# Attention and channel mix on one core: TensorE's heads and projections paired by slot parity, weighted sums one slot later

## The chip, the cores and the metric

The kernel runs on one core of a Trainium2 chip. The metric is the device time of one launch in microseconds (us), the median of three executions. TensorE is called PE here, VectorE DVE, ScalarE ACT, GpSimd POOL and the queue that issues the DMAs SP.

## What is computed

64 sequences of 256 tokens with 512 features pass two residual blocks. The change touches the first alone.

```python
q = layernorm(x) @ Wq.T + bq ; k = ctx @ Wk.T + bk ; v = ctx @ Wv.T + bv      # 16 heads of 32
attn = softmax(q @ k.T / sqrt(32))                                           # per sequence and head, 256 x 256
x = x + tanh(g_xattn) * ((attn @ v) @ Wo.T + bo)
# second block, from layernorm(x): xr, xk mix each token with the one before it
x = x + tanh(g_ffn) * sigmoid(xr @ W_r) * (square(relu(xk @ W_k)) @ W_v)
```

## The kernel before, in words

The attention pass is written as one queue of instructions for each engine, held together by semaphores that the code waits on by hand. Nothing reorders: an instruction whose semaphore is not there holds all that is behind it on its engine. Each engine runs the same outer loop of steps `s`, and each step has 16 slots `k`. In step `s` four sequences are in work at once:

- sequence `s`: `transpose_x` (slots 1 and 3), `keys` (four quarters, slots 0 to 3), `queries` (slots 8 to 11);
- sequence `s-1`: `values` (slots 4 to 7), `scores`, the row-wise scores of a head from which DVE takes the row maxima (`maximum`);
- sequence `s-2`: `scores_t`, the transposed scores of head `k` in slot `k`, which ACT turns into exponentials twice (`exp_hi`, `exp`), POOL into a low half (`probs_rest`), and `weighted`, the product with the values, `LAG` slots later;
- sequence `s-3`: the last `LAG` heads' `weighted`, `transpose_o` (slots 5 and 7), `output` (slots 12 to 15).

The products of a head (`weighted`, `scores_t`, `scores`) have f16 operands. Projections and transposes have f32 ones; a projection is three products, high by high, low by high and high by low. A quarter of `keys` or `queries` is 12 matmuls of 256 columns, one of `values` or `output` 6 of 512.

`scores` of the 16 heads of a sequence are spread by `SCORE_SLOTS = (0, 1, 2, 2, 1, 2, 1, 2, 1, 2, 1, 1)`: no head in slot 0, one in slot 1, two in slots 2 and 3, and so on. Their results go to two PSUM banks in turn, so `scores` of head `u` waits for DVE's `maximum` of head `u-2`. `scores_t` has two banks as well and waits for ACT's `exp` of head `u-2`. `weighted` has two banks, each for two heads, which DVE's `normalise` empties in the odd slots.

Projections and transposes share the two banks `acc[0]` and `acc[1]`. The transposes of slots 1 and 5 write `acc[1]`, those of slots 3 and 7 `acc[0]`. Each result is read by ACT (the high half: `transposed_hi`, `output_hi`) and then DVE (the low half: `transposed_lo`, `output_lo`), and only then is the bank free. So `keys` of slot 2 waits for `xt_lo` of slot 1's transposes, `values` of slot 4 for that of slot 3's, `values` of slot 6 and `queries` of slot 8 for `ot_lo` of the transposes of slots 5 and 7.

DVE's order in a slot is: the low half of a transpose (odd slots 1 to 7), of a projection (`projected_lo`, `values_2`, even slots), the `maximum` of each head whose scores are made in this slot, `normalise` (odd slots), and what else is due (in slot 7 the small `units` and `context_scale`, in slot 9 `context_maximum`). ACT's is: the high half of a projection, `exp_hi`, the high half of a transpose, `exp`; at the end of slot 15 it normalises the next `x`.

Of the kernel before, what the change touches and what calls it, by code (L numbers as in the profile page):

```python
# [34 lines left out]
def attention_pass(nc, psum, early, eye_sb, minus_half, mix_weights, x, ctx_t, g, wq_t, bq, wk_t, bk, wv_t, bv,  # L35
# [6 lines left out]
    H = D // HD  # L42
# [16 lines left out]
    TINY = 1e-30  # L59
    FOLD = 32  # L60
    HALVES = 4
    LAG = 3
    EXPONENT = 0x7F800000
    PAIRS = C // 2
    HP = H // PAIRS
# [5 lines left out]
    with ExitStack() as scope:  # L71
# [178 lines left out]
        def has(n):  # L250
            return 0 <= n < B
# [49 lines left out]
        def scored(n, k):  # L301

            slots = FIRST_SCORE_SLOTS if n == 1 else SCORE_SLOTS
            return range(sum(slots[:k]), sum(slots[:k + 1])) if has(n - 1) and k < len(slots) else range(0)

        def o_chunk(n, c):
            return o_first[n % 2] if c == 0 else o_rest[c - 1]
# [596 lines left out]
        def _(pe):  # L904
            def scores_t(b, n, u):
                if n <= 1 and u == 0:
                    pe.wait_ge(minus_rows, 2)
                if u == 0:
                    pe.wait_ge(max_stacked, DMA_INC * (b + 1))
                if n > 0 or u >= 2:  # L910
                    pe.wait_ge(probs_ready, H * b + u - 1)
                for t in range(T):
                    last = nc.tensor.matmul(st_bank[u % 2][:, t * S:(t + 1) * S],  # L913
                                            k_stack[n % 2][0:SROWS, u, t * P:(t + 1) * P],
                                            q_stack[n % 2][0:SROWS, u, :], start=True, stop=True)
                last.then_inc(st_psum, 1)

            def weighted(b, n, u):
                grp = u // HG
                if n == 0 and u == 0:  # L920
                    pe.wait_ge(bias_ready, 2)
                if u == 0:
                    pe.wait_ge(v_ready, 2 * b + 2)
                if u % HG == 0 and (n > 0 or grp >= 2):
                    pe.wait_ge(o_ready, G * b + grp - 1)
                pe.wait_ge(probs_lo_ready, H * b + u + 1)
                for j in range(T):
                    at = ((u % HG) * T + j) * VW
                    out = pv_bank[grp % 2][:, at:at + VW]
                    upper = pv_bank[grp % 2][:, at + HD:at + VW]  # L930
                    cols = slice(j * P, (j + 1) * P)


                    v = [v_sb[n % 2][:, t, u, :] for t in range(T)]
                    nc.tensor.matmul(out, probs_hi[u % HALVES][:, 0, cols], v[0], start=True, stop=False)  # L935
                    nc.tensor.matmul(upper, probs_lo[u % HALVES][:, 0, cols], v[0][:, HD:VW], start=False, stop=False)  # L936
                    nc.tensor.matmul(upper, probs_lo[u % HALVES][:, 1, cols], v[1][:, HD:VW], start=False, stop=False)  # L937
                    last = nc.tensor.matmul(out, probs_hi[u % HALVES][:, 1, cols], v[1], start=False, stop=True)  # L938
                last.then_inc(pv_psum, 1)

            def scores(b, n, u):
                if u == 0:
                    pe.wait_ge(k_stacked[0], STACK * (b + 1))
                    pe.wait_ge(q_stacked[0], STACK * (b + 1))
                    pe.wait_ge(ctx_top_ready, b + 3 if has(n + 2) else B)
                    if n > 0:
                        pe.wait_ge(max_copied, b)
                elif u == H // 2:
                    pe.wait_ge(k_stacked[1], STACK * (b + 1))
                    pe.wait_ge(q_stacked[1], STACK * (b + 1))  # L950
                if n > 0 or u >= 2:
                    pe.wait_ge(max_ready, H * b + u - 1)
                for j in range(T):
                    last = nc.tensor.matmul(s_bank[u % 2][:, j * S:(j + 1) * S],  # L954
                                            q_stack[n % 2][0:KROWS, u, j * P:(j + 1) * P],
                                            k_stack[n % 2][0:KROWS, u, :], start=True, stop=True)
                last.then_inc(s_psum, 1)
# [6 lines left out]
            def transpose_x(s, n, j):  # L964
                if j == 0:
                    if has(n - 4):
                        pe.wait_ge(x1_ready, 2 * (s - 4) + 2)
                    elif n >= 1:
                        pe.wait_ge(q_lo_ready, 2 * s)
                else:  # L970
                    pe.wait_ge(k_lo_ready, 2 * s + 1)
                pe.wait_ge(xn_ready, 2 * s + j + 1)
                for c in range(C):
                    last = nc.tensor.transpose(acc[1 - j][:, c * P:(c + 1) * P], x_sb[j][:, c * P:(c + 1) * P],
                                               eye_sb[:, :])
                last.then_inc(xt_psum, 1)
# [75 lines left out]
            def transpose_o(s, n, j):  # L1052

                if j == 0:
                    if has(n):
                        pe.wait_ge(k_lo_ready, 2 * s + 2)
                    elif has(n - 4):
                        pe.wait_ge(x1_ready, 2 * (s - 4) + 2)
                    pe.wait_ge(o_ready, G * (s - 2))
                elif has(n - 1):  # L1060
                    pe.wait_ge(v_ready, 2 * s - 1)
                elif has(n - 4):
                    pe.wait_ge(x1_ready, 2 * (s - 4) + 1)
                for c in range(C):
                    last = nc.tensor.transpose(acc[1 - j][:, c * P:(c + 1) * P], o_chunk(n - 3, c)[:, j, :, :].rearrange("p h d -> p (h d)"),
                                               eye_sb[:, :])
                last.then_inc(ot_psum, 1)
# [16 lines left out]
            def spread_context(b):  # L1084
                pe.wait_ge(cmax_ready, b + 1)
                nc.tensor.matmul(s_bank[0][:, P:P + FOLD], cmax[:, 0:1].to_broadcast([P, P]), fold[:, :],
                                 start=True, stop=True).then_inc(cmax_psum, 1)

            def spread_bounds(first):
# [4 lines left out]
                                            eye_sb[:, :], start=True, stop=True)  # L1094
                last.then_inc(top_psum, 1)

            def step(s, n):
                if n == -1:
                    pe.wait_ge(fold_ready, 1)
                    spread_context(0)  # L1100
                    spread_bounds(True)
                for k in range(H):
                    if (n, k) == (0, 3):
                        spread_bounds(False)
                    if n == 2 and k == 0:
                        for half in range(2):
                            keys(s, n, 0, half)
                    if k < LAG and has(n - 3):
                        weighted(s - 3, n - 3, H - LAG + k)
                    if k >= LAG and has(n - 2):  # L1110
                        weighted(s - 2, n - 2, k - LAG)
                    if has(n - 2):
                        scores_t(s - 2, n - 2, k)
                    now = scored(n, k)
                    if k in (1, 3) and has(n):
                        transpose_x(s, n, k // 2)
                    if k in (5, 7) and has(n - 3):
                        transpose_o(s, n, (k - 5) // 2)
                    for u in now[:1]:
                        scores(s - 1, n - 1, u)  # L1120
                    if k < 4 and has(n) and not (n == 2 and k < 2):
                        keys(s, n, k // 2, k % 2)
                    if 4 <= k < 8 and has(n - 1):
                        values(s, n, (k - 4) // 2, k % 2)
                    if 8 <= k < 12 and has(n):
                        queries(s, n, (k - 8) // 2, k % 2)
                    if k >= 12 and has(n - 3):
                        output(s, n, (k - 12) // 2, k % 2)
                    for u in now[1:]:
                        scores(s - 1, n - 1, u)  # L1130
                    if k == 12 and has(n - 1):
                        maxima(s - 1, n - 1)
                    if k == 12 and has(n + 2):
                        if not has(n - 1):
                            pe.wait_ge(ctx_top_ready, s + 2)
                        spread_context(s + 2)
                    if n == 1 and k in (2, 6):
                        output_bias(k)
# [14 lines left out]
            pe.wait_ge(consts, 5)  # L1153
            pe.wait_ge(biases_in, 3 * DMA_INC)
            run(pe, step)


# [599 lines left out]
```

## Time and profile before

| | |
|---|---|
| median of three executions | 3558.35 us (3557.15 to 3561.58) |
| the profiled execution | 3561.89 us, its span 3560.1 us |
| granted clock of PE over the span | 0.987 |
| busy: PE, PE's weight loads, DVE, ACT, POOL | 97%, 82%, 78%, 73%, 47% |
| attention pass | up to about 2400 us |
| channel mix pass | from about 2430 us to the end |

Busy time is the union of an engine's instructions. The ends of matmuls are modelled and overlap the next matmul, so what a matmul costs is read from its start to the next one's start. The same holds in a smaller measure for DVE and ACT, whose instructions overlap by up to 0.1 us when they follow at once.

### The profile page before, as it was taken

How to read it: one execution, taken by the hardware profiler on the slowest of the kernel's cores; microseconds unless marked ns; L12 is line 12 of the kernel's file. 1: busy time of each engine (PE TensorE's matmuls, PEld its weight loads, DVE VectorE, ACT ScalarE, POOL GpSimd, SP SyncE). 2: the span in 40 equal slices, each digit the busy share in tenths (PEclk: the TensorE clock that was granted, in tenths of full speed). 3: DMA queues.
4: the chain of work that ended last, by engine and by line, in shares of the span. 5: the costliest groups of instructions: out<-in, count | busy, mean ns of one | idle time of the engine just before them, and what ended most of it. 6: DMA issues, size and time to landing. Idle time of an engine off the chain costs nothing. (4 is left out here: it accounts for less than half of the span.)

```text
span 3560.1 us, 87586 instructions
## 1 busy us (share of the span) xinstructions
PE 3442.4 (97%) x28948; PEld 2927.6 (82%) x28948; DVE 2773.9 (78%) x6123; ACT 2611.2 (73%) x4556; POOL 1684.4 (47%) x1450
## 2 busy tenths in 40 slices
PE   5999999999999999999999999977999999999999
PEld 4788888888888888888888888856888888888888
DVE  6788888888888888888888888856777777777776
ACT  2788788878788888888888888766666666666664
POOL 1566665666666666666666666660212121212111
PEclk9999999999999999999999999978999999999999
DMA  4444444444444444445353545331212111111120
GB/s 132 123 125 140 126 137 126 137 127 136 130 131 134 127 139 123 143 118 148 114 152 114 147 118 143 106 105 49 72 47 71 47 71 47 71 47 71 47 71 36
DMA packets 412463, 377.95 MB, mean 106 GB/s; under 512 B 31857, under 2 KB 326897, under 8 KB 412402
## 3 DMA queue, kind: packets, MB, share of 16 engines
q1 hardware_dynamic: 412402, 377.16, 35.7%
q8 instruction: 36, 0.59, 0.1%
q14 instruction: 25, 0.20, 0.0%
HBM read 242.30 MB, written 134.22 MB: 106 GB/s over the span
## 5 line engine op out<-in xcount | busy, mean ns | idle before, releaser
L434 POOL TENSOR_TENSOR probs_lo<-probs,probs_hi 128x512 f16<-128x512 f32 x1024 | 1220.9, 1197 | 819.0 <-ACT probs L495 818.7
L488 ACT ACTIVATE probs_hi<-bank,exp_scale 128x512 f16<-128x512 f32 x1024 | 704.9, 688 | 287.0 <-PE bank L913 277.8
L495 ACT ACTIVATE probs<-bank,exp_scale 128x512 f32<-128x512 f32 x1024 | 707.5, 691 | 0.7 <-POOL probs_lo L434 0.7
L811 DVE TENSOR_REDUCE row_max<-bank 128x2 f32<-128x512 f32 x1024 | 666.7, 681 | 13.6 <-PE bank L954 10.8
L1308 POOL TENSOR_TENSOR tanh_r<-tanh_r,y_sb 128x512 f32<-128x512 f32 x128 | 174.1, 1391 | 867.6 <-DVE tanh_r L1537 867.6
L954 PE MATMUL bank<-k_stack,q_stack 96*128 96x256 f16 x2048 | 397.2, 275 | 7.0 <-DVE row_max L811 5.9
L913 PE MATMUL bank<-q_stack,k_stack 97*128 97x256 f16 x2048 | 394.5, 274 | 1.5 <-ACT probs L495 1.5
L935 PE MATMUL bank<-v_sb,probs_hi 128*128 128x65 f16 x2048 | 321.3, 197 | 12.3 <-POOL probs_lo L434 4.9
L984 PE MATMUL bank<-ctx_hi,wk_hi 128*128 128x256 f32 x1024 | 312.3, 305 | 17.2 <-DVE ctx_lo L719 15.4
L984 PE MATMUL bank<-xn_hi,wq_hi 128*128 128x256 f32 x1024 | 310.3, 303 | 0.1
L938 PE MATMUL bank<-v_sb,probs_hi 128*128 128x65 f16 x2048 | 309.8, 191 | 0.0
L936 PE MATMUL bank<-v_sb,probs_lo 128*128 128x33 f16 x2048 | 300.2, 181 | 0.0
L935 PEld LDWEIGHTS bank<-v_sb,probs_hi 128*128 128x128 f16 x2048 | 197.3, 96 | 121.4 <-issue 66.2
L937 PE MATMUL bank<-v_sb,probs_lo 128*128 128x33 f16 x2048 | 296.2, 178 | 0.0
L985 PE MATMUL bank<-xn_lo,wq_hi 128*128 128x256 f32 x1024 | 289.8, 283 | 0.0
L985 PE MATMUL bank<-ctx_lo,wk_hi 128*128 128x256 f32 x1024 | 289.3, 283 | 0.0
L986 PE MATMUL bank<-ctx_hi,wk_lo 128*128 128x256 f32 x1024 | 288.6, 282 | 0.0
L1647 PE MATMUL bank<-fr_hi,mr_hi 128*128 128x256 f32 x896 | 264.1, 295 | 25.1 <-DVE mr_lo L1500 14.6
L986 PE MATMUL bank<-xn_hi,wq_lo 128*128 128x256 f32 x1024 | 288.0, 281 | 0.0
L1326 ACT ACTIVATE kact<-bank 128x512 f32<-128x512 f32 x128 | 74.5, 582 | 264.1 <-PE bank L1608 264.0
L788 DVE TENSOR_TENSOR xn_lo<-bank,xn_hi 128x512 fp32r<-128x512 f32 x128 | 88.5, 692 | 220.3 <-ACT xn_hi L503 220.3
L1647 PE MATMUL bank<-fr_hi,mr_lo 128*128 128x256 f32 x896 | 253.1, 282 | 0.0
(177 smaller groups left out, 10976.8 us busy)
## 6 DMA issues: line engine op xcount, KB each, us to landing
k_stack<-parts_dram SPq DMA_DIRECT2D x384, 128.0 KB, 2.9
q_stack<-parts_dram SPq DMA_DIRECT2D x384, 128.0 KB, 2.9
ctx_raw<-in_ctx_t SPq DMA_DIRECT2D x64, 512.0 KB, 4.9
x_sb<-in_x SPq DMA_DIRECT2D x128, 256.0 KB, 3.3
parts_dram<-parts_k SPq DMA_DIRECT2D x128, 256.0 KB, 3.1
parts_dram<-parts_q SPq DMA_DIRECT2D x128, 256.0 KB, 2.5
res<-in_x SPq DMA_DIRECT2D x128, 256.0 KB, 2.8
x_dram<-res SPq DMA_DIRECT2D x128, 256.0 KB, 3.0
```

The lines of the kernel that those rows point to most:

```text
L434: nc.gpsimd.tensor_tensor(probs_lo[u % HALVES][:, :, :], probs[u % 2][:, :, :], probs_hi[u % HALVES][:, :, :], ALU.subtract).then_inc(prob ...
L488: nc.scalar.activation(probs_hi[u % HALVES][:, :, :].rearrange("p a t -> p (a t)"), st_bank[u % 2][:, :], ACT.Exp, scale=exp_scale[:, n % ...
L495: nc.scalar.activation(probs[u % 2][:, :, :].rearrange("p a t -> p (a t)"), st_bank[u % 2][:, :], ACT.Exp, scale=exp_scale[:, n % 2:n % 2 ...
L811: nc.vector.tensor_reduce(row_max[:, u, :], s_bank[u % 2][:, :].rearrange("p (j t) -> p j t", j=T), AX.X, ALU.max).then_inc(max_ready, 1)
L913: last = nc.tensor.matmul(st_bank[u % 2][:, t * S:(t + 1) * S], k_stack[n % 2][0:SROWS, u, t * P:(t + 1) * P], q_stack[n % 2][0:SROWS, u, ...
L935: nc.tensor.matmul(out, probs_hi[u % HALVES][:, 0, cols], v[0], start=True, stop=False)
L938: last = nc.tensor.matmul(out, probs_hi[u % HALVES][:, 1, cols], v[1], start=False, stop=True)
L954: last = nc.tensor.matmul(s_bank[u % 2][:, j * S:(j + 1) * S], q_stack[n % 2][0:KROWS, u, j * P:(j + 1) * P], k_stack[n % 2][0:KROWS, u, : ...
L984: nc.tensor.matmul(out, w_hi[w][:, i, cols], act_hi[:, i, :], start=(i == 0), stop=False)
L985: nc.tensor.matmul(out, w_hi[w][:, i, cols], act_lo[:, i, :], start=False, stop=False)
L986: last = nc.tensor.matmul(out, w_lo[w][:, i, cols], act_hi[:, i, :], start=False, stop=(i == C - 1))
L1647: last = nc.tensor.matmul(bank[:, j, :], left, right["r"][:, RIGHT[i], f, :], start=(fresh and j == f == k == 0), stop=(j == f == 1 and k ...
```

## The change

`LAG` becomes 4. On PE, the products of heads of a slot (`weighted`, `scores_t` and all `scores`) are gathered in one function, transposes and projections in another. In an odd slot the heads come first, in an even slot the projections. Two things follow in the text: the transposes of slots 1, 3, 5 and 7 stand behind the slot's `scores`, no longer in front of the first of them; and where a slot has two `scores`, both stand together, where before the second stood behind the projection. Nothing changes on ACT, POOL and SP, nor on DVE.

```diff
-    LAG = 3
+    LAG = 4
...
+            def heads(s, n, k):
+                if k < LAG and has(n - 3):
+                    weighted(s - 3, n - 3, H - LAG + k)
+                if k >= LAG and has(n - 2):
+                    weighted(s - 2, n - 2, k - LAG)
+                if has(n - 2):
+                    scores_t(s - 2, n - 2, k)
+                for u in scored(n, k):
+                    scores(s - 1, n - 1, u)
+
+            def projections(s, n, k):
+                if k in (1, 3) and has(n):
+                    transpose_x(s, n, k // 2)
+                if k in (5, 7) and has(n - 3):
+                    transpose_o(s, n, (k - 5) // 2)
+                if k < 4 and has(n) and not (n == 2 and k < 2):
+                    keys(s, n, k // 2, k % 2)
...
-                    if k < LAG and has(n - 3):
-                        weighted(s - 3, n - 3, H - LAG + k)
-                    if k >= LAG and has(n - 2):
-                        weighted(s - 2, n - 2, k - LAG)
-                    if has(n - 2):
-                        scores_t(s - 2, n - 2, k)
-                    now = scored(n, k)
-                    if k in (1, 3) and has(n):
-                        transpose_x(s, n, k // 2)
-                    if k in (5, 7) and has(n - 3):
-                        transpose_o(s, n, (k - 5) // 2)
-                    for u in now[:1]:
-                        scores(s - 1, n - 1, u)
...
-                    for u in now[1:]:
-                        scores(s - 1, n - 1, u)
+                    if k % 2:
+                        heads(s, n, k)
+                        projections(s, n, k)
+                    else:
+                        projections(s, n, k)
+                        heads(s, n, k)
```

The order on PE over a step, with P for a projection's quarter, w for `weighted`, t for `scores_t`, s for `scores` and x for a transpose:

```
slot     0     1      2     3      4     5      6     7      8     9     10    11   12..15
before   wtP   wtxsP  wtsPs wtxsPs wtsP  wtxsPs wtsP  wtxsPs wtsP  wtsPs wtsP  wtsP wtP each
after    Pwt   wtsxP  Pwtss wtssxP Pwts  wtssxP Pwts  wtssxP Pwts  wtssP Pwts  wtsP Pwt wtP Pwt wtP
```

## Rows read from the trace of the kernel before

**Rows 1.** Busy time in one stretch: window, length, each engine's busy us, clock, DMA.

```profile
1000.00:1500.00 500.00, 499.84 (x4935) 423.96 (x4935) 413.44 (x1003) 403.60 (x712) 318.26 (x280) 1.00 0.46 132
```

**Rows 2.** Timeline of PE: start, length, instruction; `maxima` of two steps, 58 steps apart.

```profile
197.90 0.27 PE L961 MATMUL bank<-eye_sb,row_max 128*32 128x128 f32 x1
...
2278.09 0.27 PE L961 MATMUL bank<-eye_sb,row_max 128*32 128x128 f32 x1
```

**Rows 3.** Timeline of PE, slots 1 and 2.

```profile
994.88 0.60 PE L974 MATMUL bank<-eye_sb,x_sb 128*128 128x128 f32 x4
995.32 0.38 PE L954 MATMUL bank<-k_stack,q_stack 96*128 96x256 f16 x2
...
996.96 0.20 PE L935 MATMUL bank<-v_sb,probs_hi 128*128 128x65 f16 x1
...
997.41 0.38 PE L954 MATMUL bank<-k_stack,q_stack 96*128 96x256 f16 x2
997.75 0.39 PE L984 MATMUL bank<-ctx_hi,wk_hi 128*128 128x256 f32 x1
```

**Rows 4.** Timeline of PE, slots 7 to 9.

```profile
1009.59 0.38 PE L913 MATMUL bank<-q_stack,k_stack 97*128 97x256 f16 x2
...
1010.24 0.38 PE L954 MATMUL bank<-k_stack,q_stack 96*128 96x256 f16 x2
...
1011.87 0.39 PE L954 MATMUL bank<-k_stack,q_stack 96*128 96x256 f16 x2
...
1012.32 0.38 PE L913 MATMUL bank<-q_stack,k_stack 97*128 97x256 f16 x2
1012.71 0.39 PE L954 MATMUL bank<-k_stack,q_stack 96*128 96x256 f16 x2
...
1014.38 0.20 PE L935 MATMUL bank<-v_sb,probs_hi 128*128 128x65 f16 x1
...
1016.49 0.39 PE L954 MATMUL bank<-k_stack,q_stack 96*128 96x256 f16 x2
```

**Rows 5.** Timeline of ACT, slots 15 to 1 and slot 7; idle time and releaser in brackets.

```profile
993.24 1.52 ACT L542 ACTIVATE x_sb<-x_sb,centre_a,rstd_a 128x512 f32<-128x512 f32 x2 [0.57 <-DVE centre_a L827]
994.66 0.67 ACT L488 ACTIVATE probs_hi<-bank,exp_scale 128x512 f16<-128x512 f32 x1
...
996.38 0.60 ACT L503 ACTIVATE xn_hi<-bank 128x512 fp32r<-128x512 f32 x1
...
1010.01 0.69 ACT L488 ACTIVATE probs_hi<-bank,exp_scale 128x512 f16<-128x512 f32 x1 [0.97 <-PE bank L913]
1010.59 0.68 ACT L549 ACTIVATE o_hi<-bank,o_unit 128x512 fp32r<-128x512 f32 x1
```

**Rows 6.** Timeline of DVE, slots 1 and 2, then 7 to 9.

```profile
997.00 0.69 DVE L788 TENSOR_TENSOR xn_lo<-bank,xn_hi 128x512 fp32r<-128x512 f32 x1 [3.02 <-ACT xn_hi L503]
...
998.95 0.86 DVE L795 SCALAR_TENSOR_TENSOR parts_k<-bank,bk_scaled,parts_k 128x256 f16<-128x256 f32 x2
999.73 1.28 DVE L811 TENSOR_REDUCE row_max<-bank 128x2 f32<-128x512 f32 x2
...
1011.30 0.75 DVE L802 SCALAR_TENSOR_TENSOR o_lo<-bank,o_unit,o_hi 128x512 fp32r<-128x512 f32 x1 [1.12 <-ACT o_hi L549]
1011.97 1.28 DVE L811 TENSOR_REDUCE row_max<-bank 128x2 f32<-128x512 f32 x2
1013.17 0.17 DVE L766 RECIPROCAL inv_sum<-bank 128x4 f32<-128x4 f32 x1
...
1015.03 0.67 DVE L782 TENSOR_TENSOR v_sb<-bank,v_sb 128x512 f16<-128x512 f32 x1
1015.62 1.99 DVE L811 TENSOR_REDUCE row_max<-bank 128x2 f32<-128x512 f32 x3
```

**Rows 7.** Costliest groups, from the page: instruction xcount, busy us, mean ns, idle before.

```profile
L985 PE MATMUL bank<-ctx_lo,wk_hi 128*128 128x256 f32 x1024 | 289.3, 283 | 0.0
```

**Rows 8.** Busy time of PE alone in one early stretch: window, length, busy, clock, DMA.

```profile
120.00:140.00 20.00, 16.75 (x176) 0.83 0.58 131
```

More of the change, by code:

```diff
@@ L1095, in spread_bounds @@
                 last.then_inc(top_psum, 1)
+            def heads(s, n, k):
[14 more added lines that the diff above has]
+                    keys(s, n, k // 2, k % 2)
+                if 4 <= k < 8 and has(n - 1):
+                    values(s, n, (k - 4) // 2, k % 2)
+                if 8 <= k < 12 and has(n):
+                    queries(s, n, (k - 8) // 2, k % 2)
+                if k >= 12 and has(n - 3):
+                    output(s, n, (k - 12) // 2, k % 2)
             def step(s, n):
@@ L1107, in step @@
                             keys(s, n, 0, half)
-                    if k < LAG and has(n - 3):
-                        weighted(s - 3, n - 3, H - LAG + k)
-                    if k >= LAG and has(n - 2):
-                        weighted(s - 2, n - 2, k - LAG)
-                    if has(n - 2):
-                        scores_t(s - 2, n - 2, k)
-                    now = scored(n, k)
-                    if k in (1, 3) and has(n):
-                        transpose_x(s, n, k // 2)
-                    if k in (5, 7) and has(n - 3):
-                        transpose_o(s, n, (k - 5) // 2)
-                    for u in now[:1]:
-                        scores(s - 1, n - 1, u)
[L1121 to L1128, printed above, removed]
-                    for u in now[1:]:
-                        scores(s - 1, n - 1, u)
+                    if k % 2:
[4 more added lines that the diff above has]
+                        heads(s, n, k)
                     if k == 12 and has(n - 1):
```

## The prediction

> **What bounds the kernel now.** I read the page's busy shares first, then the busy time in a stretch of the attention pass, then the timelines of PE, ACT and DVE over one step. In the stretch PE is busy 499.84 of 500 us at a granted clock of 1.00, DVE 413, ACT 404, POOL 318 [rows 1]. So attention is bound by PE's order of work, and every wait that PE takes on is added to the time in full, unless it takes the place of another. One step lasts (2278.09 - 197.90)/58 = 35.87 us [rows 2]. Of the steps, 61 (3 to 63) have all four sequences in work.
>
> PE's prices, start to start. A transpose group 995.32 - 994.88 = 0.44. A `weighted` with the `scores_t` behind it 997.41 - 996.96 = 0.45; a `scores` with the `weighted` behind it 1012.32 - 1011.87 = 0.45 [rows 3, 4]. A pair of f16 matmuls of 256 columns is 0.22, so `weighted` is 0.23. A quarter of `keys` is 996.96 - 995.32 - 0.22 = 1.42 here; I take 1.38, the least seen in the pass, which makes the waits longer by 0.04 at most. A quarter of `values` is 1011.87 - 1010.24 - 0.22 = 1.41 (taken as 1.39, `output` the same), one of `queries` 1016.49 - 1014.38 - 0.45 - 0.22 = 1.44 [rows 3, 4].
>
> PE already waits a little: `keys` of slot 2 starts 0.34 behind the `scores` in front of it and not 0.14, so 0.20, until DVE's low half ends at 997.69 [rows 3, 6]. `scores` of slot 8 starts 0.39 behind `scores_t` and not 0.22, so 0.17 [rows 4]; slot 6 has one like it. With about 0.1 at slot 3's transposes (an estimate from the same timeline) this is 0.64 a step.
>
> **The change part by part.** *What it saves.* Sixteen times a step PE goes from projections back to heads; afterwards eight times. `weighted` and `scores_t` behind a projection take 0.45, and `scores` and `weighted` behind each other also 0.45 [rows 3, 4], so the crossing costs between 0 and 0.02. At 0.015 the eight are worth 0.12 a step, 7 us in all. There's no more to win from fewer changes of operand type: in front of a projection nothing is seen either.
>
> *LAG.* `weighted` of head k-4 stands in front of `scores_t` of head k in the same slot. ACT's `exp_hi` of head k waits for both, and the second is later anyway: 0. The probabilities have a slot more to become ready: 0. DVE's `normalise` now reads heads that PE has made in its own slot. It matters in slot 15 alone, where DVE is idle otherwise: the centre for the next `x` would be there about when PE starts slot 0, and ACT reaches it 0.7 later: 0, and if that cover is gone, some tenths a step. No DMA is moved, and the waits of SP (stacks, saves, maxima) have over 3 us of room by the order above.
>
> *What it adds: waits of PE.* Projections now follow in pairs (slots 1 and 2, 3 and 4, and so on), so between the transposes of an odd slot and the projection that needs their bank there is one quarter, where before there were one quarter and a slot's heads. And heads follow in pairs, with three or four `scores` almost in a row, against two banks that DVE empties in 0.60 to 0.68 each. I walk through one step. Time 0 is the start of slot 0's `keys`. Prices of the others: ACT starts `exp_hi` 0.42 behind the start of `scores_t` (1010.01 - 1009.59), so 0.20 behind the end of the pair; I take that 0.20 for everything that follows PE. ACT's pace is 0.59 (1010.59 - 1010.01 is 0.58), the pair that normalises `x` 1.42 [rows 4, 5]. From ACT's high half to DVE's low half it is 0.62 for `x` (996.38 to 997.00) and 0.71 for `o` (1010.59 to 1011.30). From DVE's start to PE it is 0.75 (997.00 to 997.75), and for `o_lo` 0.81 (0.75 and the same 0.06). From `maximum` to `scores` it is 0.74 (1011.97 to 1012.71) [rows 3 to 6]. DVE's pace: `maximum` 0.60, `xn_lo` 0.61, `o_lo` 0.67, `projected_lo` 0.78, `normalise` 0.73, the same with the small work of slot 7 1.86, `values_2` 0.60 [rows 6]. A projection that has waited takes 0.10 more: its first matmul shows 0.39 where one in a row shows 0.28 [rows 3, 7].
>
> - Slot 2, `keys`: ACT normalises `x` from 0.72 to 2.14, then has two `exp_hi` and one `exp` (3.91), the high half; DVE 4.53; PE may go on at 5.28. It is there at 4.31 (`keys` 1.38, twice `weighted` and `scores_t`, `scores`, transposes, `keys` 1.38). Wait 0.97.
> - Slots 2 and 3, four `scores` (heads 1 to 4): made at 7.21 and 7.43; head 3 needs head 1's maximum, begun 7.63, so 8.37 against 8.10: 0.27. Head 4: 8.97 against 8.59: 0.38.
> - Slot 4, `values`: transposes at 9.19, ACT 9.82, DVE 10.44, PE 11.19 against 11.00: 0.19.
> - Slot 5, `scores` of head 7: DVE comes from that low half with two maxima, `normalise` and `projected_lo` to head 5's maximum at 13.76, so 14.50 against 14.02: 0.48.
> - Slot 6, `values`: transposes 14.72, ACT 15.35, DVE 16.06, PE 16.87 against 16.54: 0.33.
> - Slot 7, head 10: DVE has two maxima, `normalise`, `values_2` in front of head 8's maximum at 19.26, so 20.00 against 19.70: 0.30.
> - Slot 8, `queries`: transposes 20.22, DVE 21.56, PE 22.37 against 22.04: 0.33.
> - Slot 9, head 13: behind `o_lo` at 21.56 DVE has two maxima, 1.86, `values_2` and then head 11's maximum at 25.89, so 26.63. PE is there at 25.26, since it has only `queries` and two slots' heads in between: 1.37. Before, this `scores` stood behind slot 9's `queries`, at 1016.49, and head 11's maximum was begun at 1015.62 [rows 4, 6]: it was just covered.
>
> From slot 10 on I find no wait: one `scores` a slot, banks free 2 us ahead. The sum is 4.62, with four times 0.10 it is 5.02. The old waits (0.64) are at the same places and go: a step is 35.87 - 0.64 - 0.12 + 5.02 = 40.13, so 4.26 more. 61 steps give 260 us; the steps at either end, which have some of the waits, I put at 6 (two or three steps at half of it). On the profiled execution (3561.9, which is 3.5 above the median) this is 3828, against the median 3824. I say 3825.
>
> The bounds of the nine waits: 0.05 on each price moves them by about 0.1 each, so 0.9 a step or 55 us either way. Should DVE and ACT be slower where they run beside each other, they grow.
>
> One rule of the Trainium skill bears on the 0.10. The trace shows the first matmul behind a wait 0.11 longer than one in a row [rows 3, 7]. "TensorE: Matmul & The Clock Gate", section "Step-by-step: what each phase is for", has weight loads pulled ahead of matmuls in flight while matmuls stay in order; if a load were also had ahead of a wait, the four waits would cost no refill and the time be 24 us less, 3800. The row speaks against it.
>
> **The rivals.** *Only the transposes wait* (0.08). The `scores` find their bank free since PE, held at the projections, gives DVE time. Then 0.97 + 0.19 + 0.33 + 0.33 + 0.40 = 2.22, less 0.76, is 1.46 a step: 89 us, 3648. For it: DVE has 17% to spare [rows 1]. Against: the order on DVE puts the maxima behind the very low halves that PE waits for.
>
> *The clock falls* (0.10). With 4.6 of 40.1 us idle, in lumps of up to 1.4, PE is busy 88%. In a window of 20 us early on in which PE was busy 84% and idle in lumps, the granted clock was 0.83, so part of it ran at 1.2 GHz and not 2.4 [rows 8]. That is 3.4 us lost in the window. Once a step, with some 1.4 taken back from the waits, it would be 2 us a step, 122 in all: 3947. Against: the waits are short and most of them stand alone. The same page, section "A second HAM failure mode: psum-queue depth-cycling", tells of a kernel whose short idle times between groups of matmuls made the clock swing; the rows so far show falls only where PE is idle more than here.
>
> *It gets faster* (0.04). The mechanism is the place where heads and projections meet: if the chain from transposes over ACT and DVE to the next projection fits behind one quarter, no wait is added, the old ones go, and 0.12 + 0.64 = 0.76 a step is won: 3558 - 46 = 3512. It decides at a chain of 0.20 + 0.62 + 0.75 = 1.57 for `x` and 0.20 + 0.71 + 0.81 = 1.72 for `o`, without any queue, against a quarter of 1.38 or 1.39. The chain is longer even so, and the case needs the `scores` to be covered too. If the waits stayed as they are, 7 us would be won, 3551, which is hardly told from no change.
>
> **How the numbers follow.** The forecast has 0.78. Its own range is 3765 to 3885. To hold 8 in 10 over all, with prices that I know to 0.05 and two rivals on either side, I take 3730 to 3930. A difference of 0.2%, 7 us, is about what a measurement of this kernel tells from none. Slower by more has 0.96, within it 0.01, faster 0.03.
>
> **What would show it.** A step of about 40.1 us between two `maxima`; PE at 87 to 89% busy in 1000 to 1500; idle time in front of `keys` in slot 2 released by `xn_lo`, of `values` and `queries` in slots 6 and 8 by `o_lo`, near 1.0 and 0.3; and the longest wait, 1.4, in front of slot 9's second `scores`, released by `row_max`. The channel mix must be unchanged at some 1130 us. If slot 9 waits less than 0.5, my order on DVE is wrong; if the granted clock is under 0.97 in that stretch, it was the clock; if PE is 99% busy and the step under 35.9, the third rival is right.

## The result and the profile after

The changed kernel takes 3810.16 us in the median (3804.48 to 3810.79, four executions) against 3558.85 us for the one before. The ratio is 1.0702, 95% interval 1.0683 to 1.0720. The forecast was 3825 us.

The profiled execution took 3804.48 us, its span 3802.7. First the busy time of the same stretch of attention as in [rows 1], in the same columns:

```profile
1000.00:1500.00 500.00, 461.09 (x4428) 385.55 (x4424) 373.20 (x896) 360.93 (x637) 283.40 (x251) 1.00 0.41 120
```

PE is busy 461.09 of 500 us where it had 499.84. The prediction had 87 to 89% and this is 92%. The granted clock is still 1.00. Every engine does less in the same time, none more: nothing has become a new bound by its load, and what grew is PE's idle time. Two `maxima` that are 58 steps apart, as in [rows 2], from PE's timeline (start, length, instruction):

```profile
198.18 0.27 PE L961 MATMUL bank<-eye_sb,row_max 128*32 128x128 f32 x1
...
2524.24 0.27 PE L961 MATMUL bank<-eye_sb,row_max 128*32 128x128 f32 x1
```

A step lasts (2524.24 - 198.18)/58 = 40.10 us, where it lasted 35.87. The difference, 4.24, over 58 steps is 246 us: all of the 242.6 by which the two spans differ, and 3 us come back outside these steps. The channel mix is unchanged: from its first product with `W_r` to the end 1128 us before, 1127 after. Now who waits for whom, in ten steps of each kernel. The columns are who waited, for what, us in total, times, longest. Before (1000 to 1359):

```profile
DVE xn_lo L788 <- ACT xn_hi L503: 33.4, 20, 3.0
DVE o_lo L802 <- ACT o_hi L549: 21.0, 20, 1.1
...
PEld bank L954 <- DVE row_max L811: 5.6, 20, 0.3
```

And after (1000 to 1401):

```profile
DVE xn_lo L788 <- ACT xn_hi L503: 40.9, 20, 2.6
DVE o_lo L802 <- ACT o_hi L549: 33.7, 20, 1.7
...
PEld bank L954 <- DVE row_max L811: 33.1, 50, 1.5
...
PEld bank L984 <- DVE xn_lo L788: 9.3, 10, 0.9
...
PEld bank L1026 <- DVE o_lo L802: 6.8, 10, 0.7
...
PEld bank L984 <- DVE o_lo L802: 3.0, 5, 0.6
...
PEld bank L1026 <- DVE xn_lo L788: 2.3, 10, 0.2
```

L954 is `scores`, L984 a product of `keys` or `queries`, L1026 one of `values`. The idle time of the weight loads in front of `scores` has grown sixfold, and five times a step instead of two; `values` and `queries` have become waiters for the low halves, and `keys` waits for one longer. `queries` is listed five times in ten steps only; the other five stand in the same view under "issue". Those waits one by one, from the timeline of PE's weight loads over one step (start, length, instruction, in brackets the idle time before it and what ended it):

```profile
1131.51 0.19 PEld L984 LDWEIGHTS bank<-ctx_hi,wk_hi 128*128 128x128 f32 x1 [0.91 <-DVE xn_lo L788]
1134.63 0.11 PEld L954 LDWEIGHTS bank<-k_stack,q_stack 96*128 96x128 f16 x2 [0.39 <-DVE row_max L811]
1135.22 0.11 PEld L954 LDWEIGHTS bank<-k_stack,q_stack 96*128 96x128 f16 x2 [0.49 <-DVE row_max L811]
1137.47 0.19 PEld L1026 LDWEIGHTS bank<-wv_hi,ctx_hi 128*128 128x128 f32 x1 [0.20 <-DVE xn_lo L788]
...
1140.78 0.11 PEld L954 LDWEIGHTS bank<-k_stack,q_stack 96*128 96x128 f16 x2 [0.58 <-DVE row_max L811]
1143.26 0.19 PEld L1026 LDWEIGHTS bank<-wv_hi,ctx_hi 128*128 128x128 f32 x1 [0.68 <-DVE o_lo L802]
...
1148.78 0.19 PEld L984 LDWEIGHTS bank<-xn_hi,wq_hi 128*128 128x128 f32 x1 [0.62 <-DVE o_lo L802]
1152.99 0.11 PEld L954 LDWEIGHTS bank<-k_stack,q_stack 96*128 96x128 f16 x2 [1.46 <-DVE row_max L811]
```

Weight loads run somewhat ahead of their matmuls, so their idle time overstates a wait. The loss is the start of the instruction less the start it has in a row with its forerunner. By this, as the mean over 59 steps, with the forecast behind it:

| place | wait | forecast |
|---|---|---|
| slot 2, `keys` | 0.90 | 0.97 |
| slot 3, first `scores` | 0.28 | 0.27 |
| slot 3, second `scores` | 0.37 | 0.38 |
| slot 4, `values` | 0.19 | 0.19 |
| slot 5, second `scores` | 0.47 | 0.48 |
| slot 6, `values` | 0.41 | 0.33 |
| slot 7, second `scores` (0.40 from pair to pair less 0.11) | 0.29 | 0.30 |
| slot 8, `queries` (0.34 in one half of the steps, 0.42 in the other) | 0.38 | 0.33 |
| slot 9, second `scores` | 1.32 | 1.37 |
| sum | 4.61 | 4.62 |

DVE in slots 7 to 9 shows why the last is the longest. It is the timeline of DVE, to be read beside [rows 6]:

```profile
1147.98 0.75 DVE L802 SCALAR_TENSOR_TENSOR o_lo<-bank,o_unit,o_hi 128x512 fp32r<-128x512 f32 x1 [1.65 <-ACT o_hi L549]
1148.64 1.28 DVE L811 TENSOR_REDUCE row_max<-bank 128x2 f32<-128x512 f32 x2
1149.84 0.17 DVE L766 RECIPROCAL inv_sum<-bank 128x4 f32<-128x4 f32 x1
...
1151.65 0.69 DVE L782 TENSOR_TENSOR v_sb<-bank,v_sb 128x512 f16<-128x512 f32 x1
1152.26 1.88 DVE L811 TENSOR_REDUCE row_max<-bank 128x2 f32<-128x512 f32 x3
```

DVE stands idle for 1.65 us in front of `o_lo`, although the `scores` of slot 7 are made (from 1145.87 to 1146.62), since their maxima are written behind it. Then it has 4.3 us of work to the maximum that PE needs (begun 1152.26), and from the start of slot 8's `queries`, 0.8 after `o_lo`'s, PE brings 2.9 us of its own.

### The profile page after: what moved, and what is told of

It is laid out like the page before. It is cut to its first block and busy times, and to the rows that moved or that the text cites. A ratio compares the mean times of both kernels' runs of the same rounds, so it can differ in the third digit from the quotient of the medians.

```text
span 3802.7 us, 87586 instructions
## 1 busy us (share of the span) xinstructions
PE 3501.9 (92%) x28948; PEld 2950.7 (78%) x28948; DVE 2796.4 (74%) x6123; ACT 2608.6 (69%) x4556; POOL 1671.5 (44%) x1450
## 5 line engine op out<-in xcount | busy, mean ns | idle before, releaser
L434 POOL TENSOR_TENSOR probs_lo<-probs,probs_hi 128x512 f16<-128x512 f32 x1024 | 1206.3, 1181 | 1091.8 <-ACT probs L495 1087.6
L954 PE MATMUL bank<-k_stack,q_stack 96*128 96x256 f16 x2048 | 384.0, 274 | 123.0 <-DVE row_max L811 107.7
L984 PE MATMUL bank<-ctx_hi,wk_hi 128*128 128x256 f32 x1024 | 306.0, 299 | 63.4 <-DVE xn_lo L788 47.1
L954 PEld LDWEIGHTS bank<-k_stack,q_stack 96*128 96x128 f16 x2048 | 171.6, 97 | 233.6 <-DVE row_max L811 214.4
L984 PE MATMUL bank<-xn_hi,wq_hi 128*128 128x256 f32 x1024 | 305.4, 298 | 13.4 <-DVE o_lo L802 13.3
L984 PEld LDWEIGHTS bank<-ctx_hi,wk_hi 128*128 128x128 f32 x1024 | 195.1, 191 | 79.0 <-DVE xn_lo L788 59.6
```

The lines of the kernel that those rows point to most:

```text
L434: nc.gpsimd.tensor_tensor(probs_lo[u % HALVES][:, :, :], probs[u % 2][:, :, :], probs_hi[u % HALVES][:, :, :], ALU.subtract).then_inc(prob ...
L984: nc.tensor.matmul(out, w_hi[w][:, i, cols], act_hi[:, i, :], start=(i == 0), stop=False)
```

## The experiments

In each kernel only the lines shown differ from the one named. Steps are taken between `maxima` 58 steps apart, as above. The theory is the prediction's: each engine works its queue in order, PE loses at the nine places and nowhere else. The rivals say that the lag takes part, that the waits of one kind only stand in for the other's, or that distance on PE alone counts.

**The lag alone.** On the kernel before:

```diff
-    LAG = 3
+    LAG = 4
```

> The kernel before with LAG = 4 and nothing else. My theory: the lag costs nothing and gives nothing (weighted waits for nothing new, and exp_hi waits for scores_t anyway), so 3559 within 4 us and a step of 35.87. Rival, the later weighted sums hold DVE's normalise or ACT's exp_hi and through them PE: 3580 or more.

Measured: 3553.32 us (3548.87 to 3556.46), ratio 0.9982 (0.9973 to 0.9992). The step is 35.88. So the lag costs nothing in a step, as forecast, but it gives some 6 us outside the steady steps, which I hadn't seen: to the first `maxima` it takes 84.2 and not 86.6 us, and from the last one to the channel mix's first product with `W_r` 85.1 and not 88.4. The clock may have a share in this: over the span it is 0.989 and not 0.987.

**The pairs alone.** On the changed kernel:

```diff
-    LAG = 4
+    LAG = 3
```

> The changed kernel with LAG back at 3. My theory: the paired order is all of the loss, so 3810 within 6 us, the step 40.1, the nine waits unchanged. Rival: part of the loss is the lag, then it is faster than 3795.

Measured: 3815.14 us (3813.41 to 3817.87), ratio 1.0718 (1.0701 to 1.0736), step 40.11 as with the lag of 4. The paired order is the whole loss. The waits did not stay the same, though. The weight loads in slots 1 and 2, in the timeline:

```profile
1131.25 0.10 PEld L935 LDWEIGHTS bank<-v_sb,probs_hi 128*128 128x128 f16 x1 [0.61 <-POOL probs_lo L434]
1134.16 0.19 PEld L984 LDWEIGHTS bank<-ctx_hi,wk_hi 128*128 128x128 f32 x1 [0.32 <-DVE xn_lo L788]
```

With the lag of 3 `weighted` of slot 1 waits for POOL, and `keys` of slot 2 waits less in its place: the step has the same length, so the end of the chain over ACT is where it was. The lag of 4 takes the wait in slot 1 away, but its gain is swallowed by the next wait.

**The second scores behind the projection again**, on the changed kernel:

```diff
-                for u in scored(n, k):
+                for u in scored(n, k)[:1 if k % 2 else None]:
                     scores(s - 1, n - 1, u)
...
                         projections(s, n, k)
+                        for u in scored(n, k)[1:]:
+                            scores(s - 1, n - 1, u)
                     else:
```

> The changed kernel, but in odd slots the second scores stands behind the projection again. My theory (in-order queues, two banks of scores): the waits in front of slot 3's and 7's second scores and the 1.33 of slot 9 go, slot 3's first (0.27) stays, that of values in slot 4 goes; those of slots 6 and 8 grow to 0.56, since ACT is then what is late. Sum of waits and refills 2.7 and not 5.0: 3810 - 61 x 2.36 + 4 = 3670. Rival, PE waits for transposes and the maxima's waits only take their place: 3780 or more. Rival, all waits come from the scores: 3600 or less.

Measured: 3700.16 us (3696.95 to 3702.5), ratio 1.0392 (1.0375 to 1.0410), step 38.33. Both rivals fall, and the size is 30 us off. The timeline of the weight loads over one step, the waits whose releaser the trace names:

```profile
1090.36 0.19 PEld L984 LDWEIGHTS bank<-ctx_hi,wk_hi 128*128 128x128 f32 x1 [1.17 <-DVE xn_lo L788]
1093.47 0.11 PEld L954 LDWEIGHTS bank<-k_stack,q_stack 96*128 96x128 f16 x2 [0.40 <-DVE row_max L811]
1101.13 0.19 PEld L1026 LDWEIGHTS bank<-wv_hi,ctx_hi 128*128 128x128 f32 x1 [0.63 <-DVE o_lo L802]
1106.55 0.19 PEld L984 LDWEIGHTS bank<-xn_hi,wq_hi 128*128 128x128 f32 x1 [0.63 <-DVE o_lo L802]
```

The four waits of the theory are there and the other five are gone. So 110 of the 251 us are lost since the two `scores` of a slot stand together. What is over: slot 2's is 1.16 and not 0.97, and one of 0.23 has come in front of slot 0's `keys`. With the refill of slot 0 that is 0.5 a step, the missing 30 us. Both come from slots 13 to 15, which in the forecast had no share; the section on the hardware has what the traces show there.

**The transposes in front of the heads**, on the changed kernel:

```diff
+                    if k in (1, 3) and has(n):
+                        transpose_x(s, n, k // 2)
+                    if k in (5, 7) and has(n - 3):
+                        transpose_o(s, n, (k - 5) // 2)
                     if k % 2:
                         heads(s, n, k)
                         projections(s, n, k)      # without the transposes
```

> The changed kernel, but in slots 1, 3, 5 and 7 the transposes stand in front of the slot's heads. My theory: ACT's exp_hi of the slot stands in front of the high half on ACT and is tied to scores_t, which now comes 0.43 later, and the transposes of slots 5 and 7 now wait for the bank (0.47 and 0.29); waits and refills 4.8 and not 5.0: 3796, within 12. Rival, only the distance on PE between the transposes and the next projection counts, so 0.67 us or more of heads cover four waits: 3810 - 61 x 1.2 = 3737 or less.

Measured: 3803.09 us (3801.76 to 3807.79), ratio 1.0686 (1.0668 to 1.0704), step 40.04. Moving the four transposes 0.67 us and more ahead of the projections behind them wins 7 us where the rival has 73. In the timeline of the weight loads the waits have changed hands:

```profile
1139.47 0.14 PEld L1065 LDWEIGHTS bank<-eye_sb,o_first 128*128 128x128 f32 x1 [0.65 <-DVE parts_k L795]
1142.72 0.19 PEld L1026 LDWEIGHTS bank<-wv_hi,ctx_hi 128*128 128x128 f32 x1 [0.73 <-DVE o_lo L802]
1145.25 0.14 PEld L1065 LDWEIGHTS bank<-eye_sb,o_first 128*128 128x128 f32 x1 [0.47 <-DVE v_sb L782]
```

The transposes of slots 5 and 7 now wait for the bank, by 0.53 and 0.36 on PE, and the low half behind them isn't earlier. Those of slot 1 wait too, 0.24 that I hadn't expected and for which the trace names no releaser, and `keys` of slot 2 waits 0.61 and not 0.90.

**The maxima first on DVE.** The changed kernel with PE's order untouched; in DVE's loop:

```diff
+                    if k in (1, 3, 5, 7):
+                        for u in scored(n, k):
+                            maximum(s - 1, n - 1, u)
                     if k in (1, 3) and has(n):
                         transposed_lo(s, k // 2)
...
-                    for u in scored(n, k):
-                        maximum(s - 1, n - 1, u)
+                    if k not in (1, 3, 5, 7):
+                        for u in scored(n, k):
+                            maximum(s - 1, n - 1, u)
```

> The changed kernel, PE's order untouched; on DVE, in slots 1, 3, 5 and 7, the maxima of the slot stand in front of the low half of the transposes. My theory: slot 9's wait of 1.33 is DVE's order (two maxima standing behind o_lo), and falls to the 0.27 that two banks cost by themselves; slot 5's falls from 0.48 to 0.27, the others stay. Waits and refills 3.7 and not 5.0, 1.34 less a step: 3810 - 82 = 3728. Rival, PE makes three or four scores in a row faster than DVE can reduce them, whatever its order: then the waits of scores stay and the time is above 3790.

Measured: 3731.59 us (3729.79 to 3733.11), ratio 1.0485 (1.0469 to 1.0501), step 38.89. Who waits for whom, ten steps (1000 to 1389), `scores` being L958 here:

```profile
PEld bank L958 <- DVE row_max L811: 20.8, 50, 0.5
PEld bank L988 <- DVE xn_lo L788: 9.3, 10, 0.9
PEld bank L1030 <- DVE o_lo L802: 6.8, 10, 0.7
```

The longest wait of `scores` falls from 1.5 to 0.5, their sum from 33.1 to 20.8; the waits for the low halves are those of before this edit to the tenth. Slot 9's is 0.28 now (0.39 from pair to pair less 0.11), slot 5's too. So 1.04 of its 1.32 was DVE's order, and 0.28 is what two banks cost.

**The high half first on ACT.** The changed kernel; in ACT's loop:

```diff
+                    if k == 1 and has(n):
+                        transposed_hi(s, n, 0)
                     if has(n - 2):
                         exp_hi(s - 2, n - 2, k)
-                    if k in (1, 3) and has(n):
-                        transposed_hi(s, n, k // 2)
+                    if k == 3 and has(n):
+                        transposed_hi(s, n, 1)
```

> The changed kernel, on ACT in slot 1 the high half of the transposes in front of exp_hi. My theory: the 0.90 in front of slot 2's keys is ACT's queue (normalising, three exponentials, then the high half); one exponential less in front is 0.59: 3810 - 36 = 3774. Rival, what counts is the one quarter of keys between transposes and the next projection: the wait stays, 3800 or more.

Measured: 3773.39 us (3769.59 to 3775.93), ratio 1.0607 (1.0593 to 1.0622), step 39.55. Slot 2's wait is 0.32. What held PE there was an exponential too many in front of the high half on ACT, and only the rest is that one quarter of `keys` is too short a cover.

**The way back: the same two orders in the kernel before.** There DVE is idle for 1.0 and 1.1 us in front of `o_lo` [rows 6] while the first `scores` of slots 5 and 7 are ready.

```diff
+                    if k in (5, 7):
+                        for u in scored(n, k)[:1]:
+                            maximum(s - 1, n - 1, u)
                     if k in (1, 3) and has(n):
                         transposed_lo(s, k // 2)
...
-                    for u in scored(n, k):
+                    for u in scored(n, k)[1 if k in (5, 7) else 0:]:
                         maximum(s - 1, n - 1, u)
```

> The kernel before (LAG 3, its own order on PE); on DVE, in slots 5 and 7, the maximum of the slot's first scores stands in front of o_lo, where DVE is idle for 1.0 and 1.1 us. My theory: the two waits of PE (0.16 in slot 6, 0.17 in slot 8) go and nothing new comes: 61 x 0.33 = 20 less, 3539. Rival, o_lo comes later and PE waits for it instead: 3555 or more.

Measured: 3534.70 us (3533.41 to 3537.02), ratio 0.9933 (0.9919 to 0.9946), step 35.50: 0.36 less, against 0.33.

**The pairs where I had found no wait.** The kernel before with that order on DVE and LAG 4; on PE `projections` then `heads` in slots 0, 10, 12 and 14, `heads` then `projections` in 11, 13 and 15, the old order elsewhere.

```diff
+                    if k in (10, 12, 14, 0):
+                        projections(s, n, k)
+                        heads(s, n, k)
+                    elif k in (11, 13, 15):
+                        heads(s, n, k)
+                        projections(s, n, k)
+                    else:
                         ...
```

> The same order on DVE as before_first_maximum, LAG 4, and the paired order on PE in slots 10 to 15 and 0 alone, where the walk finds no wait. 7 us less from the lag and 3 from three or four crossings fewer: 3530. Rival, the pairs bring waits there too (slot 0's context or slot 14's bank): above 3539.

Measured: 3566.40 us (3563.40 to 3572.02), ratio 1.0024 (1.0015 to 1.0033), step 36.19. The rival is right: 0.22 in front of slot 0's `keys`, and 0.56 in front of slot 2's. I had been wrong that those slots are free.

**The same with the high half first on ACT** (the edit above).

> pairs_where_covered, and on ACT in slot 1 the high half of the transposes stands in front of exp_hi. If ACT's queue is what keeps PE at keys in slot 2, its wait of 0.2 goes: 12 us less, 3518. If exp_hi comes too late for it in turn, no gain.

Measured: 3534.30 us (3533.49 to 3536.39), ratio 0.9931 (0.9918 to 0.9945), step 35.64. Slot 2's wait is gone, and it gave 32 us instead of 12, since it had been 0.56 and not 0.2.

**No pairs at all.** The old order on PE throughout, LAG 4, the first maximum and the high half in front as above.

> PE's order of before throughout, LAG 4, on DVE the first maximum of slots 5 and 7 in front of o_lo, on ACT in slot 1 the high half in front of exp_hi. If the waits that pairs_where_covered added (0.22 in front of slot 0's keys, 0.4 more in front of slot 2's) come from pairing slots 14, 15 and 0, this one has neither: step 35.50 - 0.2 = 35.3, 3535 - 6 - 12 = 3517. If they come from the lag or from ACT's order, 3530 or more.

Measured: 3516.15 us (3515.41 to 3521.62), ratio 0.9889 (0.9874 to 0.9904), step 35.34. This beats both kernels, by 1.1% and 7.7%. Its busy time in the stretch:

```profile
1000.00:1500.00 500.00, 500.00 (x5011) 433.98 (x5008) 423.57 (x1020) 409.91 (x724) 323.92 (x284) 1.00 0.46 133
```

PE is never idle there. What is left of waits in a step is 0.08 at slot 5's transposes and at most 0.02 at any other place.

**Pairs in slots 10 to 13 alone**, on top of that.

> lag4_maximum_hi_first with the paired order on PE in slots 10 to 13 alone: two to three crossings fewer a step, 0.04 x 61 = 2 us less than it, 3515. A difference of 2 us may not show; if a crossing costs more than I put it at, it would be 3510 or less; if pairs bring a wait even here, 3525 or more.

Measured: 3531.39 us (3529.92 to 3535.74), ratio 0.9931 (0.9918 to 0.9945), step 35.60. Even these two pairs of slots lose 15 us: waits of 0.24 in front of slot 2's `keys` and of some 0.1 at slot 3's transposes are back.

## Where the prediction was right and where it missed

*The bound and PE's prices.* PE alone sets the time: the step is its work plus its waits, before (35.87) and after (40.10, forecast 40.13). The work priced from [rows 3, 4] holds.

*The saving.* Eight crossings at 0.015 are 0.12. With 4.61 of waits, 0.40 of refill and 0.64 of old waits gone, the sum is 35.87 - 0.64 - 0.12 + 5.01 = 40.12 against 40.10. This fits 0.12, but other terms are known to some 0.05 only. The traces show the crossing itself: in both kernels the way from a projection's last matmul to the `scores_t` behind it takes 0.01 to 0.02 more than the parts take in a row. No run shows the saving alone, since each pair that was tried brought a wait larger than it.

*The waits.* The sum agrees to 0.01, in part by luck: slots 2 and 9 are 0.07 and 0.05 less, slots 6 and 8 are 0.08 and 0.05 more, and these cancel. That the two largest waits stood in the order on ACT and DVE was shown by changing that order alone: 1.04 off slot 9's and 0.58 off slot 2's.

*The refill.* In the changed kernel the first `values` matmul behind a wait takes 0.34 to the next one where it takes 0.23 in a row, that of `keys` 0.22 and not 0.12, that of `queries` 0.21 and not 0.12: 0.09 to 0.11 each. Rows of PE's timeline, the first two from the changed kernel behind the wait of slot 2, the last two from the kernel before, slot 1, where nothing waits:

```profile
1131.51 0.39 PE L984 MATMUL bank<-ctx_hi,wk_hi 128*128 128x256 f32 x1 [0.70 <-DVE xn_lo L788]
1131.74 0.28 PE L985 MATMUL bank<-ctx_lo,wk_hi 128*128 128x256 f32 x1
...
995.46 0.36 PE L984 MATMUL bank<-ctx_hi,wk_hi 128*128 128x256 f32 x1
995.66 0.28 PE L985 MATMUL bank<-ctx_lo,wk_hi 128*128 128x256 f32 x1
```

The last two show that the prediction read its 0.10 from a comparison that doesn't carry it. A first matmul behind heads is long without any wait (0.36, and 0.20 to the next), so most of the difference in [rows 3, 7] is no refill. That the size came out is luck: in pairs, the projection that waits stands behind another one, where 0.12 is the price in a row.

The weight load does not run ahead of a wait: that of L984 begins at 1131.51 as its matmul does. By the Trainium skill's "TensorE: Matmul & The Clock Gate", "Step-by-step: what each phase is for", weight loads are pulled ahead of matmuls in flight. That one is also had ahead of a wait is not seen here.

*The steps that missed.* By the profiled executions the forecast was 266 us more and 243 was measured, by the medians 251. The 58 steps are 246 of that, forecast 247. All else was forecast at 19, three more full steps and "the steps at either end, which have some of the waits" at 6; it was -3. To the first `maxima` it took 80.9 us and not 86.6, from the last one to the channel mix's first product with `W_r` 84.0 and not 88.4, and the steps in between at either end took about 8 more. "The lag: 0" is a part of this: it gives 5 to 6 us outside the steady steps, by the two runs that change it alone. The granted clock is another, which the sum left out, and may overlap the first: over the span it is 0.987 before and 0.991 after. From that I estimate 46 us of full clock missing before (0.013 of 3560) and 34 after (0.009 of 3803), all at the ends, since it is 1.00 in the steady steps of both. How the rest is shared out, no run shows. A sign missed too: PE was to be 87 to 89% busy and was 92%. The prediction took each wait for idle time in full, but a matmul's modelled end lies some 0.16 behind the next one's start (0.28 long, 0.12 apart), so nine waits show 1.5 us less idle a step. A last step was wrong and did no harm: that slots 12 to 15 and 0 have cover to spare. The runs with pairs there show 0.2 to 0.6 of wait from them. In the changed kernel there was none in slot 0, and slot 2's was already set by ACT.

*The rivals.* "Only the transposes wait" falls with the table: the five waits of `scores` make 2.75 of the 4.61. "The clock falls" does not happen in steady work: the granted clock is 1.00 with waits of up to 1.3 us in every step. The Trainium skill's "TensorE: Matmul & The Clock Gate", "A second HAM failure mode: psum-queue depth-cycling", tells of a kernel whose short idle times made the clock swing; with nine waits a step this trace shows no such swing. "It gets faster" would need the waits covered, and they aren't.

## What to carry to other kernels

When an engine is busy all the time, the order of its queue is also the cover for every chain that runs over the other engines and back. Before two blocks are brought together, write down for each semaphore how much work stands between its cause and its waiter, and price the chain with the queues it passes through. Here 0.12 us a step was won and 4.4 lost. The cheaper gain lay on the other engines: an instruction that is ready but written behind one that waits, as DVE's maxima behind `o_lo`, was worth 24 us by moving a loop, and one exponential on ACT about 12 more, by difference: with the lag it took the kernel from 3534.70 to 3516.15, and the lag alone gives 6.

## What the runs showed of the hardware

DVE and POOL hold each other up in some pairs of instructions. In `pairs_10_to_13`, slots 13 to 15, the timeline of both:

```profile
1012.63 0.74 DVE L721 SCALAR_TENSOR_TENSOR ctx_lo<-ctx_raw,ctx_scale,ctx_hi 128x512 fp32r<-128x512 f32 x1
1012.79 1.15 POOL L459 TENSOR_TENSOR rstd_a<-var_eps_a,minus_half 128x2 f32<-128x2 f32 x1
1013.89 1.74 DVE L721 SCALAR_TENSOR_TENSOR ctx_lo<-ctx_raw,ctx_scale,ctx_hi 128x512 fp32r<-128x512 f32 x1
1013.91 1.16 POOL L434 TENSOR_TENSOR probs_lo<-probs,probs_hi 128x512 f16<-128x512 f32 x1
...
1016.28 0.51 DVE L829 SCALAR_TENSOR_TENSOR centre_a<-mean_var_a,rstd_a 128x2 f32<-128x2 f32 x1
```

And in `lag4_maximum_hi_first`, the same slots:

```profile
1006.51 0.74 DVE L721 SCALAR_TENSOR_TENSOR ctx_lo<-ctx_raw,ctx_scale,ctx_hi 128x512 fp32r<-128x512 f32 x1
1006.57 1.71 POOL L434 TENSOR_TENSOR probs_lo<-probs,probs_hi 128x512 f16<-128x512 f32 x1
1007.77 1.05 DVE L721 SCALAR_TENSOR_TENSOR ctx_lo<-ctx_raw,ctx_scale,ctx_hi 128x512 fp32r<-128x512 f32 x1
...
1009.48 0.51 DVE L829 SCALAR_TENSOR_TENSOR centre_a<-mean_var_a,rstd_a 128x2 f32<-128x2 f32 x1
```

The same `ctx_lo` takes 0.74, 1.05 or 1.74 us, and `probs_lo` 1.16 or 1.71. Where `probs_lo` starts as `ctx_lo` is under way, it is the one that takes longer, by 0.55; where it is under way itself or they start together, `ctx_lo` is held, here by up to 1.0. The ends tell more than the lengths. The held `ctx_lo` ends 0.54 and 0.56 behind the end of `probs_lo` (1008.82 behind 1008.28, 1015.63 behind 1015.07), and the held `probs_lo` 1.03 behind the end of `ctx_lo` (1008.28 behind 1007.25), however long they have overlapped. This looks like one of them holding something that both need until it is done; what it is no run shows.

The second `ctx_lo` stands in front of the centre of the next `x` on DVE. In `pairs_10_to_13`, `pairs_where_covered`, `pairs_covered_hi_first` and `second_scores_behind` it takes 1.74 in every steady step, and the centre comes 0.4 to 0.6 behind the start of slot 0's `keys`; in the kernel before and in `lag4_maximum_hi_first` it takes 1.05, and the centre comes 0.3 ahead of it. With the centre the high half on ACT and `keys` of slot 2 are late. Where `keys` of slot 0 waits, in `second_scores_behind` and the two runs with pairs up to slot 0, the trace names `ctx_lo` itself in a part of the steps, here in `second_scores_behind`:

```profile
1046.31 0.19 PEld L984 LDWEIGHTS bank<-ctx_hi,wk_hi 128*128 128x128 f32 x1 [0.46 <-DVE ctx_lo L719]
```

No run takes the overlap with POOL away, so that it is the whole cause of these waits is argued, not shown. In the changed kernel the first of the two is held (1.38) and the centre still comes in time.
